# The last two tiles' results summed by token on TensorE, with the closing part inside each branch on the number of tiles

## The chip, the cores and the metric

One core of a Trainium2 chip runs the whole program. The metric is the device time of one execution in microseconds, median of the runs. Below, the engines are TensorE (PE; its weight loads are listed as PEld), VectorE (DVE), ScalarE (ACT), GpSimd (POOL) and SyncE (SP), which here issues nearly all plain transfers; a "q" behind the name is the engine's sequencer or queue.

## The reference, cut to what matters

```
B, S, D, F = 4, 256, 128, 512                  # 1024 tokens in 4 batches
s0, s1 = relu(x @ swi[0]) @ swo[0], relu(x @ swi[1]) @ swo[1]
eo     = relu(x @ wi[label[b]]) @ wo[label[b]] # per batch, 5 to choose from
w      = softmax(relu(concat(eo, s0, s1)[:, 0] @ g1) @ g2)   # from each batch's first token
X      = eo * w[0] + s0 * w[1] + s1 * w[2]

logits = X @ Wg + bg                           # 8 experts
topv, topi = top_k(logits, 2);  p = softmax(topv)
out = X
for e in range(8):                             # for both choices k of a token
    xs = X * p[k]
    y  = (silu(xs @ W1[e]) * (xs @ W3[e])) @ W2[e]
    out += where(topi[k] == e, y, 0)
result = x + out
```

So each of 1024 tokens makes two pairs (token, expert), 2048 pairs in all, and a token's result is x + X plus the outputs of its two pairs.

## The kernel before, in words

The kernel has two halves. In the first, the four batches go one after the other through the three feed-forward branches, the gate, the routing logits and the choice of two experts. For each pair a slot is worked out, so that an expert's pairs lie together, and GpSimd scatters the pair's row (128 values of X, the pair's number in column D, its weight in column D + 1; `ROW` is D + 4, so two columns are unused) into a DRAM tensor `slot_rows`. Each expert's last tile is filled up with rows from `pad`, whose pair number is `NOWHERE` = 2048.

In the second half the slots are worked through in tiles of 128 slots, each with one expert's weights. How many tiles there are depends on the data: at most `TILES` = 23, at least `ALWAYS` = 17; with these inputs it is 20, numbered 0 to 19. Tiles 0 to 3 are written out (`HEAD`), tiles 4 to 15 run in a hardware loop of 2 x 6 steps, and from tile 16 on each engine goes through nested branches on the number of tiles (`others`): if the tile is the last one, `finish`, otherwise a `step` and the next branch. Only one of the branches' ends is taken, and each holds its own copy of `finish`.

A tile takes these steps. SyncE loads 128 rows of `slot_rows` into one of six buffers `slot_x`. TensorE transposes them, ScalarE and VectorE split them in a high and a low part (`slot_x_hi`, `slot_x_lo`), TensorE multiplies by W1 and W3 (three products each), ScalarE takes silu (L549), VectorE multiplies (`gated_hidden`, L815 copies the pair numbers, L817 multiplies), TensorE transposes the result (L1072), ScalarE copies it (L553), and TensorE multiplies by W2 (`slot_down`, L1081, four products into `y_ps`, which are `banks[1]` and `small` in turn). Then VectorE copies the 128x128 result to one of three buffers `y_sb` (`copy_y`, L825), and GpSimd scatters it by pair number to a DRAM tensor `pair_out` (`store_pairs`, L441; numbers beyond the last are dropped). TensorE's order is: transpose of the next tile, hidden transpose of the tile before, W2 of the tile two before, W1 and W3 of the next. In `finish` it does the hidden transposes and W2 products that are left: of the last tile j, W2 of j - 2, j - 1 and j.

The closing part stands behind the branches. SyncE waits until the scatters of the last tiles have landed (L335, L338), loads `pair_out` back in four parts (`PARTS`), one per batch of 256 tokens (L350, 256 KB each), and stores the four batches of the result (L354). A token is row p and column t of a [128, 8] grid (token p * 8 + t of the pair tensors). VectorE adds each part's two pairs of a token to `base` (= x + X, which GpSimd has formed in L411 in place of `x_tok`): two adds per part (L884, L885), and each part's store waits for its second add.

```
sp.wait_ge(s_tab, 5)          # SyncE, ahead of the late tiles' loads:
late_row = row_of(EARLY)      # tile_row, written by VectorE in L807
used = count_used(sp)
```

This is the one place where the second half waits for the table of late tiles; TensorE has no tile to work on until the load of tile 5 behind it has landed. In the middle of the kernel the loads of W2 (L300) are the last of SyncE's weight loads; its next transfer is the load of tile 0, which waits for VectorE's table of early tiles (L733). At the very start GpSimd writes constants (memsets and iotas, L368) until its first real work, L420; later it also splits weights (L415).

## Time and profile before

| | |
|---|---|
| median of 3 runs | 134.11 us (132.25 to 134.4) |
| the profiled execution | 132.68 us, of which the profiled span is 130.8 us |
| TensorE busy | 112.1 us (86% of the span) |
| VectorE, ScalarE, GpSimd busy | 60.3, 65.7, 55.9 us |
| mean granted TensorE clock | 0.961 of full speed |
| scatters of pair results (L441) | 20, one per tile |

The profiled execution is one of several; the other 1.9 us of its time lie outside the span. All times in rows are from the span's start. Busy shares are means over stages with different limits; TensorE's 86% holds for the stages in front of the closing part, and the last three fortieths of the span show no TensorE work.

### The profile page before, as it was taken

What the parts mean: (1) busy time and instruction counts of PE and PEld (TensorE: products, weight loads), DVE (VectorE), ACT (ScalarE), POOL (GpSimd) and SP (SyncE); (2) the same over time, 40 slices, a digit from 0 to 9 for tenths busy, and PEclk for the clock granted to TensorE, in tenths of its full rate; (3) what the DMA queues carried; (4) which work ended last, traced back from release to release, by engine and by line L of the source; (5) the groups of instructions that cost most, each with busy time, mean ns of one, the idle gap of its engine ahead of it and who ended that gap; (6) DMA issues with size and microseconds to landing.
All of it is one profiled execution on the core that took longest, in us unless ns stands there. A gap on an engine that the chain in (4) does not pass through costs nothing.

```text
span 130.8 us, 2992 instructions
## 1 busy us (share of the span) xinstructions
PE 112.1 (86%) x854; PEld 101.6 (78%) x855; DVE 60.3 (46%) x221; ACT 65.7 (50%) x139; POOL 55.9 (43%) x71
## 2 busy tenths in 40 slices
PE   6898999999999899888985999999999999991000
PEld 6798999999999799766873998888999888890000
DVE  0500367525755634676980555333345543440063
ACT  3584578867845840177532654564556445530000
POOL 6230740389178758905833333332443333446000
PEclk9999999999999999999999999999999999999555
DMA  4999999999302001222422222111112000001373
GB/s 88 311 283 334 368 363 379 382 316 298 106 21 66 1 21 57 62 55 70 116 81 65 67 63 60 27 29 23 41 39 56 32 20 25 20 23 45 93 279 122
DMA packets 18434, 16.04 MB, mean 123 GB/s; under 512 B 2272, under 2 KB 14565, under 8 KB 18418
## 3 DMA queue, kind: packets, MB, share of 16 engines
q1 hardware_dynamic: 16976, 13.57, 34.1%
q0 software_dynamic: 1152, 2.13, 5.1%
q8 instruction: 9, 0.15, 0.4%
q10 hardware_dynamic: 290, 0.14, 0.4%
q14 instruction: 7, 0.06, 0.2%
HBM read 12.57 MB, written 3.52 MB: 123 GB/s over the span
## 4 chain that ended last, share of the span: by engine, by line
PE 61%; DMA 13%; DVE 10%; issue 5%; ACT 4%; POOL 3%; SPq 2%; POOLq 0%
PE cond_out L951 12%; PE bank L1072 6%; PE small L1081 5%; PE bank L1081 5%; PE cond_out L895 5%; PE cond_out L893 5%; PE cond_out L894 5%; PE bank L893 4%; DMA wi_raw<-slot_rows 3%; DMA wi_raw<-pair_out 3%; PE bank L894 3%; PE bank L895 3%; DMA wi_raw<-in_L_cond_swi 3%; POOL slot_rows L406 2%; DMA slot_rows<-rows,slot_u 2%
## 5 line engine op out<-in xcount | busy, mean ns | idle before, releaser
L441 POOL DMA_INDIRECT pair_out<-y_sb,pair_no x20 | 19.7, 983 | 35.2 <-DVE y_sb L825 32.8
L951 PE MATMUL cond_out<-h_sb,wo_sb 128*128 128x128 f32 x192 | 24.6, 279 | 0.3 <-ACT h_sb L481 0.3
L406 POOL DMA_INDIRECT slot_rows<-rows,slot_u x16 | 16.2, 1011 | 19.5 <-DVE slot_u L698 15.9
L951 PEld LDWEIGHTS cond_out<-h_sb,wo_sb 128*128 128x128 f32 x192 | 22.7, 192 | 0.7 <-issue 0.5
L549 ACT ACTIVATE h_sb<-cond_out,wi_raw 128x512 f32<-128x512 f32 x20 | 13.7, 686 | 18.1 <-PE cond_out L895 18.1
L893 PE MATMUL cond_out<-w_hi,slot_xlo 128*128 x40 | 17.5, 437 | 0.0
L811 DVE TENSOR_TENSOR slot_xlo<-tokens_ps,slot_xhi 128x128 fp32r<-128x128 f32 x18 | 5.2, 289 | 24.3 <-ACT slot_xhi L545 24.3
L481 ACT ACTIVATE h_sb<-bank 128x512 f32<-128x512 f32 x22 | 13.0, 598 | 6.0 <-PE bank L895 5.3
L895 PE MATMUL cond_out<-w_hi,slot_xhi 128*128 x40 | 15.8, 396 | 0.0
L894 PE MATMUL cond_out<-w_lo,slot_xhi 128*128 x40 | 15.7, 391 | 0.0
L817 DVE SCALAR_TENSOR_TENSOR h_sb<-cond_out,wi_raw,h_sb 128x512 f32<-128x512 f32 x20 | 14.8, 740 | 0.0
L553 ACT ACTIVATE h_sb<-bank 128x512 f32<-128x512 f32 x20 | 11.9, 597 | 5.1 <-PE bank L1072 5.0
L893 PE MATMUL bank<-xT_hi,wi_lo 128*128 128x256 f32 x44 | 13.5, 308 | 0.8 <-DVE wi_lo L615 0.7
L1072 PE MATMUL bank<-wg_ident,h_sb 128*128 128x128 f32 x80 | 12.2, 274 | 0.4 <-issue 0.4
L894 PE MATMUL bank<-xT_lo,wi_hi 128*128 128x256 f32 x44 | 12.4, 282 | 0.0
L895 PE MATMUL bank<-xT_hi,wi_hi 128*128 128x256 f32 x44 | 12.4, 282 | 0.0
L1072 PEld LDWEIGHTS bank<-wg_ident,h_sb 128*128 128x128 f32 x80 | 9.2, 141 | 2.3 <-DVE h_sb L817 0.8
L1081 PE MATMUL small<-w_sb,h_sb 128*128 x80 | 10.7, 276 | 0.0
L1081 PE MATMUL bank<-w_sb,h_sb 128*128 x80 | 10.6, 275 | 0.0
L1081 PEld LDWEIGHTS small<-w_sb,h_sb 128*128 128x128 f32 x80 | 9.7, 192 | 0.1
L1081 PEld LDWEIGHTS bank<-w_sb,h_sb 128*128 128x128 f32 x80 | 9.7, 192 | 0.0
L415 POOL TENSOR_TENSOR w_lo<-w_raw,w_hi 128x1024 fp32r<-128x1024 f32 x4 | 9.5, 2368 | 0.1
(129 smaller groups left out, 180.0 us busy)
## 6 DMA issues: line engine op xcount, KB each, us to landing
w_raw<-in_L_ffn_W SPq DMA_DIRECT2D x16, 256.0 KB, 4.9
w_sb<-in_L_ffn_W SPq DMA_DIRECT2D x8, 256.0 KB, 5.8
wi_raw<-slot_rows SPq DMA_DIRECT2D x20, 66.0 KB, 1.9
wi_raw<-in_L_cond_wi SPq DMA_DIRECT2D x4, 256.0 KB, 4.5
wo_sb<-in_L_cond_wo SPq DMA_DIRECT2D x4, 256.0 KB, 5.7
wi_raw<-pair_out SPq DMA_DIRECT2D x4, 256.0 KB, 3.9
wi_raw<-in_L_cond_swi SPq DMA_DIRECT2D x2, 256.0 KB, 3.5
wo_sb<-in_L_cond_swo SPq DMA_DIRECT2D x2, 256.0 KB, 4.2
```

Of the source, the lines that this page charges most:

```text
L406: pool.indirect_dma_start(slot_rows[:, :], bass.IndirectOffsetOnAxis(slot_u[:, r:r + 1], 0), rows[:, r, :], None).then_inc(s_rows_out[u == ...
L441: pool.indirect_dma_start(pair_out[:, :], bass.IndirectOffsetOnAxis(pair_no[:, j % STEPS:j % STEPS + 1], 0), y_sb[:, j % OUTS, :], None, b ...
L481: A(h_sb[:, q, p * KP * S:(p + 1) * KP * S], hidden_bank(g)[:, :], ACT.Relu).then_inc(s_relu, 1)
L549: A(act1[:, p, :], u1_ps[p], ACT.Silu, scale=slot_x[:, i, D + 1:D + 2]).then_inc(s_silu, 1)
L553: A(hidT[:, p, :], hT_ps[:, :], ACT.Copy).then_inc(s_hTc, 1)
L817: V.scalar_tensor_tensor(hid[:, p, :], u3_ps[p], slot_x[:, i, D + 1:D + 2], act1[:, p, :], ALU.mult, ALU.mult).then_inc(s_mul, 1)
L893: mm(o, lhs[1], rhs[0], start=start, stop=False)
L894: mm(o, lhs[0], rhs[1], start=False, stop=False)
L895: return mm(o, lhs[0], rhs[0], start=False, stop=stop)
L951: ins = mm(o, wo_sb[:, wi_of(u, q), k, :], h_sb[:, q, k * S + h * P:k * S + (h + 1) * P], start=(k == 0), stop=(k == KC - 1))
L1072: ins = tr(hT_ps[:, k * P:(k + 1) * P], hid[:, p, k * P:(k + 1) * P], ident[:, :])
L1081: ins = mm(y_ps[p][:, 0:D], hidT[:, p, k * P:(k + 1) * P], w, start=(k == 0), stop=(k == KC - 1))
```

## The change

The results of the last two tiles, j - 1 and j, don't go through `pair_out`. VectorE copies them to `last_y` instead of `y_sb` (`keep_y`), and TensorE sums them by token: for each of the 8 columns t of tokens, a 128x128 matrix with a one where the slot's token is the column's token p (`one_hot`) is multiplied by `last_y`, for both tiles into the same PSUM block `last_ps`. VectorE makes `one_hot` by comparing `token_no` (an iota of all 1024 token numbers, the same in each partition) with a token number that now travels with each slot's row in column D + 2 (`mark_tokens`), and it adds `last_ps` to `base` in four parts (`add_last`). The pairs of these two tiles stay zero in `pair_out`, for which SyncE clears the whole tensor, 1 MB, behind the loads of W2. GpSimd leaves out the last two scatters, and SyncE waits for those up to j - 2. `last_y` and `one_hot` lie in `wo_sb`, `token_no` in `w13_raw`, `last_ps` in `cond_out`, all free by then. As the number of tiles decides which tiles are the last two, the closing parts of SyncE and VectorE stand inside each branch, and TensorE's summing products in each `finish`.

```diff
--- before.py
+++ after.py
@@ -175,6 +175,11 @@
         y_sb = sb("y_sb", [P, OUTS, D])
         pair_no = sb("pair_no", [P, STEPS], U32)
 
+        last_y = wo_sb.rearrange("p s k d -> p (s k d)")[:, 2 * T:2 * T + 2 * D].rearrange("p (i d) -> p i d", d=D)
+        last_ps = [cond_out[:, i // 2, (i % 2) * BANK:(i % 2) * BANK + TPB * D].rearrange("p (t d) -> p t d", d=D)
+                   for i in range(B)]
+        token_no = w13_raw[:, 0, :]
+        one_hot = wo_sb.rearrange("p s k d -> p (s k d)")[:, 0:2 * T].rearrange("p (i t) -> p i t", t=T)
         pairs_sb = wi_raw[:, 0:2 * TOPK, :].rearrange("p r (c d) -> p (r c) d", d=D)
         pair_of = pairs_sb.rearrange("p (t k) d -> p t k d", k=TOPK)
         slot_x = wi_raw[:, 2 * TOPK:, :].rearrange("p t f -> p (t f)")[:, 0:STEPS * ROW].rearrange("p (t c) -> p t c", c=ROW)
@@ -198,6 +203,7 @@
         PARTS = [(TPB * b, TPB * (b + 1)) for b in range(B)]
         s_back = [sem(f"pairs_loaded{i}") for i in range(len(PARTS))]
         s_out = sem("out_stored")
+        s_zero, s_tno, s_hot, s_keep, s_acc = sem("pairs_cleared"), sem("token_numbers_ready"), sem("one_hot_ready"), sem("last_y_kept"), sem("last_tiles_summed")
 
         s_pool, s_const, s_pad = sem("pool_step"), sem("constants_ready"), sem("pad_ready")
         s_w13l, s_base = sem("w13_lo_ready_gpsimd"), sem("base_ready")
@@ -291,7 +297,7 @@
                 c = load_chosen_wi(b)
                 load_w13(b - 1)
                 load_chosen_wo(b, c)
-            sp.wait_ge(s_pad, 2)
+            sp.wait_ge(s_pad, 3)
 
             sp.dma_start(slot_rows[E * REGION:, :], pad[:, :]).then_inc(s_fill, 16)
             for e in range(B - 1, E):
@@ -299,6 +305,9 @@
             for e in range(E):
                 sp.dma_start(w2_sb[:, e, :].rearrange("p (k d) -> p k d", d=D),
                              W2[e].rearrange("(k p) d -> p k d", p=P)).then_inc(s_w2, 16)
+
+            sp.dma_start(pair_out.rearrange("(p r) d -> p r d", r=PAIRS),
+                         pad[:, 0:D].unsqueeze(1).to_broadcast([P, PAIRS, D])).then_inc(s_zero, 16)
 
             def row_of(j):
                 return sp.value_load(tile_row[0:1, bass.ds(j, 1)], min_val=0, max_val=SLOT_ROWS - P)
@@ -334,24 +343,31 @@
             def wait_stored(j):
                 sp.wait_ge(s_pair[j % OUTS], 16 * (j // OUTS + 1))
 
+            back = pair_out.rearrange("(p r) d -> p r d", r=PAIRS)
+            o = out.rearrange("b (p t) d -> p b (t d)", t=TPB)
+
+            def closing():
+                for i, (a, b) in enumerate(PARTS):
+                    sp.dma_start(pairs_sb[:, TOPK * a:TOPK * b, :], back[:, TOPK * a:TOPK * b, :]).then_inc(s_back[i], 16)
+                for i in range(B):
+                    sp.wait_ge(s_res, i + 1)
+                    sp.dma_start(o[:, i, :], x_of_batch[:, i, :]).then_inc(s_out, 16)
+
             def wait_others(j):
-                with sp.If(used > j):
+
+                if j + 2 == TILES:
+                    closing()
+                    return
+                with sp.If(used < j + 3):
+                    closing()
+                with sp.Else():
                     wait_stored(j)
-                    if j + 1 < TILES:
-                        wait_others(j + 1)
+                    wait_others(j + 1)
                 sp.end_ifs()
 
-
-            for j in range(ALWAYS - OUTS, ALWAYS):
+            for j in range(ALWAYS - 2 - OUTS, ALWAYS - 2):
                 wait_stored(j)
-            wait_others(ALWAYS)
-            back = pair_out.rearrange("(p r) d -> p r d", r=PAIRS)
-            for i, (a, b) in enumerate(PARTS):
-                sp.dma_start(pairs_sb[:, TOPK * a:TOPK * b, :], back[:, TOPK * a:TOPK * b, :]).then_inc(s_back[i], 16)
-            o = out.rearrange("b (p t) d -> p b (t d)", t=TPB)
-            for i in range(B):
-                sp.wait_ge(s_res, i + 1)
-                sp.dma_start(o[:, i, :], x_of_batch[:, i, :]).then_inc(s_out, 16)
+            wait_others(ALWAYS - 2)
             sp.wait_ge(s_out, 16 * len(PARTS))
 
         @block.gpsimd
@@ -375,6 +391,7 @@
             pool.memset(pad[:, :], 0.0).then_inc(s_pad, 1)
             pool.wait_ge(s_pad, 1)
             pool.memset(pad[:, D:D + 1].bitcast(I32), NOWHERE).then_inc(s_pad, 1)
+            pool.memset(pad[:, D + 2:D + 3], float(NOWHERE)).then_inc(s_pad, 1)
 
             link(pool.memset(earlier[:, :], 1.0))
             pool.affine_select(out=earlier[:, :], in_=earlier[:, :], compare_op=ALU.is_gt, fill=0.0, base=0,
@@ -395,6 +412,8 @@
             for u in range(NU):
                 r = rows[:, TOPK * TPB * u:TOPK * TPB * (u + 1), D].bitcast(I32)
                 count(r.rearrange("p (t k) -> p t k", k=TOPK), [[TOPK, TPB], [1, TOPK]], start=TOPK * TPB * u, mult=PAIRS)
+                r = rows[:, TOPK * TPB * u:TOPK * TPB * (u + 1), D + 2]
+                count(r.rearrange("p (t k) -> p t k", k=TOPK), [[1, TPB], [0, TOPK]], start=TPB * u, mult=NT)
 
             assert (B, E) == (4, 8)
 
@@ -442,11 +461,16 @@
                                         y_sb[:, j % OUTS, :], None, bounds_check=TOPK * T - 1,
                                         oob_is_err=False).then_inc(s_pair[j % OUTS], 16)
 
-            for j in range(TILES):
-                if j < ALWAYS:
+            pool.wait_ge(s_w13h, 2 * E)
+            pool.wait_ge(s_w13ld, 4)
+            pool.iota(token_no.rearrange("p (t q) -> p t q", q=P), pattern=[[1, NT], [NT, P]], base=0, channel_multiplier=0,
+                      allow_small_or_imprecise_dtypes=True).then_inc(s_tno, 1)
+            pool.wait_ge(s_zero, 16)
+            for j in range(TILES - 2):
+                if j < ALWAYS - 2:
                     store_pairs(j)
                 else:
-                    with pool.If(used > j):
+                    with pool.If(used > j + 2):
                         store_pairs(j)
                     pool.end_ifs()
                 if j == HEAD:
@@ -748,7 +772,7 @@
             wi_lo_of(1)
             x_lo(1)
             x_lo(2)
-            dve.wait_ge(s_const, 11 + NU)
+            dve.wait_ge(s_const, 11 + 2 * NU)
 
             def gate(u):
                 gate_input(u)
@@ -854,10 +878,42 @@
             for j in range(3, HEAD):
                 step(0, j)
 
+            def add_last(i):
+                a, b = PARTS[i]
+                dve.wait_ge(s_acc, i + 1)
+                link(V.tensor_tensor(base[:, a:b, :], base[:, a:b, :], last_ps[i], ALU.add))
+
+            def closing():
+
+                done = steps[0]
+                dve.wait_ge(s_base, 2)
+                for i in range(B - 1):
+                    add_last(i)
+                for i, (a, b) in enumerate(PARTS):
+                    if i == 1:
+                        add_last(B - 1)
+                    dve.wait_ge(s_back[i], 16)
+                    part = slice(a, b)
+                    link(V.tensor_tensor(res[:, part, :], base[:, part, :], pair_of[:, part, 0, :], ALU.add))
+                    V.tensor_tensor(res[:, part, :], res[:, part, :], pair_of[:, part, 1, :], ALU.add).then_inc(s_res, 1)
+                steps[0] = done
+
+            def mark_tokens(j, i):
+                V.tensor_scalar(one_hot[:, i, :], token_no, slot_x[:, j % STEPS, D + 2:D + 3], None, ALU.is_equal).then_inc(s_hot, 1)
+
+            def keep_y(j, i):
+                dve.wait_ge(s_td, j + 1)
+                V.tensor_copy(last_y[:, i, :], y_ps[j % 2][:, 0:D]).then_inc(s_keep, 1)
+
             def finish(j):
+                dve.wait_ge(s_tno, 1)
+                mark_tokens(j - 1, 0)
                 gated_hidden(j, j % 2, j % STEPS)
-                for k in range(j - 2, j + 1):
-                    copy_y(0, k)
+                copy_y(0, j - 2)
+                mark_tokens(j, 1)
+                keep_y(j - 1, 0)
+                keep_y(j, 1)
+                closing()
 
             def others(j):
 
@@ -876,13 +932,6 @@
                     step(n, HEAD + i)
             used = count_used(dve)
             others(ALWAYS - 1)
-
-            dve.wait_ge(s_base, 2)
-            for i, (a, b) in enumerate(PARTS):
-                dve.wait_ge(s_back[i], 16)
-                part = slice(a, b)
-                link(V.tensor_tensor(res[:, part, :], base[:, part, :], pair_of[:, part, 0, :], ALU.add))
-                V.tensor_tensor(res[:, part, :], res[:, part, :], pair_of[:, part, 1, :], ALU.add).then_inc(s_res, 1)
 
         @block.tensor
         def _(pe):
@@ -974,7 +1023,7 @@
             def route(u):
                 pe.wait_ge(s_yT, u + 1)
                 if u == 0:
-                    pe.wait_ge(s_const, 11 + NU)
+                    pe.wait_ge(s_const, 11 + 2 * NU)
                 else:
                     pe.wait_ge(s_row, 2 * u)
                 for t in range(TPB):
@@ -1112,6 +1161,16 @@
                 transpose_h(j, j % 2)
                 slot_down(j - 1, (j - 1) % 2, expert[i - 1])
                 slot_down(j, j % 2, expert[i])
+                pe.wait_ge(s_hot, 2)
+                pe.wait_ge(s_keep, 1)
+                for part, (a, b) in enumerate(PARTS):
+                    for t in range(a, b):
+                        mm(last_ps[part][:, t - a, :], one_hot[:, 0, t * P:(t + 1) * P], last_y[:, 0, :], start=True, stop=False)
+                        if t == 0:
+                            pe.wait_ge(s_keep, 2)
+                        ins = mm(last_ps[part][:, t - a, :], one_hot[:, 1, t * P:(t + 1) * P], last_y[:, 1, :],
+                                 start=False, stop=True)
+                    ins.then_inc(s_acc, 1)
 
             def others(j, expert, i):
 
```

## Rows read from the trace of the kernel before

**Rows 1.** Chain that ended last, 112 to 131: start us, us, what.
```profile
114.75 0.91 PE small L1081 x8
...
116.81 0.62 POOL pair_out L441
...
119.50 2.15 DMA pair_out<-y_sb,pair_no
...
121.84 0.34 SPq L350
...
122.75 4.22 DMA wi_raw<-pair_out
...
128.24 0.42 DVE x_tok L885
```

**Rows 2.** Instructions in order, 112 to 131: start, us, engine, line, operation [idle before].
```profile
112.97 0.29 DVE L825 COPY y_sb<-bank 128x128 f32<-128x128 f32 x1
...
114.38 0.15 DVE L815 COPY pair_no<-wi_raw 128x1 uint32<-128x1 uint32 x1 [1.11 <-ACT h_sb L549]
...
115.68 0.29 DVE L825 COPY y_sb<-small 128x128 f32<-128x128 f32 x1 [0.49 <-PE small L1081]
...
117.09 0.29 DVE L825 COPY y_sb<-bank 128x128 f32<-128x128 f32 x1 [1.11 <-PE bank L1081]
118.12 0.29 DVE L825 COPY y_sb<-small 128x128 f32<-128x128 f32 x1 [0.74 <-PE small L1081]
...
126.08 0.42 DVE L884 TENSOR_TENSOR x_tok<-x_tok,wi_raw 128x256 f32<-128x256 f32 x1
...
126.99 0.42 DVE L884 TENSOR_TENSOR x_tok<-x_tok,wi_raw 128x256 f32<-128x256 f32 x1
...
127.79 0.42 DVE L884 TENSOR_TENSOR x_tok<-x_tok,wi_raw 128x256 f32<-128x256 f32 x1
```

**Rows 3.** Line L441, all 20 scatters: from issue to landing.
```profile
DMA to landing us min/median/max: 2.1/2.3/3.5
```

**Rows 4.** Line L441, 116 to 118 alone, the scatter of tile 17.
```profile
DMA to landing us min/median/max: 3.5/3.5/3.5
```

**Rows 5.** DMA queues, 118 to 119.5: packets, MB, share of 16 engines.
```profile
q8 instruction: 1, 0.02, 3.8%
```

**Rows 6.** Groups by line and shape: operation xcount | busy us, mean ns | idle before.
```profile
L619 DVE TENSOR_TENSOR w_lo<-w_raw,w_hi 128x1024 fp32r<-128x1024 f32 x4 | 4.8, 1219 | 1.3 <-ACT w_hi L474 1.3
```

**Rows 7.** Stretches: us, busy (instructions) of PE, PEld, DVE, ACT, POOL; PEclk, DMA, GB/s.
```profile
118.20:120.60 2.40, 0.00 (x0) 0.00 (x0) 0.21 (x1) 0.00 (x0) 1.96 (x2) 1.00 0.19 61
120.60:131.00 10.40, 0.00 (x0) 0.00 (x0) 3.22 (x8) 0.00 (x0) 0.00 (x0) 0.50 0.46 155
```

**Rows 8.** GpSimd's instructions in order of time, whole span.
```profile
2.43 0.14 POOL L368 IOTA expert_no<- 128x8 f32 x1
...
2.72 0.16 POOL L368 IOTA tile_no<- 1x23 f32 x1
...
8.56 1.27 POOL L420 TENSOR_TENSOR wi_lo<-wi_raw,wi_hi 128x512 fp32r<-128x512 f32 x1 [4.46 <-ACT wi_hi L470]
...
51.66 2.36 POOL L415 TENSOR_TENSOR w_lo<-w_raw,w_hi 128x1024 fp32r<-128x1024 f32 x1
...
63.85 0.97 POOL L406 DMA_INDIRECT slot_rows<-rows,slot_u  x1 [0.30 <-issue]
64.85 0.74 POOL L411 TENSOR_TENSOR x_tok<-rows,x_tok 128x256 f32<-128x256 f32 x1
```

**Rows 9.** SyncE's queue in order of time: the eight loads of W2.
```profile
21.78 9.52 SPq L300 DMA_DIRECT2D w_sb<-in_L_ffn_W  x8
```

**Rows 10.** SyncE's waits: line, for whom: us in total, times, longest.
```profile
SPq L304 <- DVE tile_row L733: 19.1, 1, 19.1
```

**Rows 11.** VectorE's instructions in order of time, 63.9 to 67.3.
```profile
64.35 0.61 DVE L798 TENSOR_SCALAR tile_exp<-tl_exp 1x18 int32<-1x18 f32 x1
...
67.04 0.17 DVE L807 TENSOR_SCALAR tile_row<-tl_row 1x18 int32<-1x18 f32 x1
```

## The prediction

> **What bounds the kernel now.** I read the chain of waits of the closing part first, then the order of time around it, then the landings of the pair stores, because everything that the change touches late in the kernel lies behind the last tiles. The chain shows a serial tail [rows 1]: tile 17's product ends at 115.66 us, VectorE copies it (115.68 [rows 2]), GpSimd issues its scatter at 116.81, and then the scatters of tiles 18 and 19, the last at 119.50. That one lands 2.15 later, at 121.65. Only then does SyncE issue the four loads of the stored pairs (first at 121.84); the third lands at 126.97, and VectorE's add for it starts at 126.99 [rows 2]; the last add starts at 128.24 and ends at 128.66, and 2.1 us later the span is over. The last product, tile 19's, is done when its copy starts at 118.12 [rows 2]; from there to the span's end at 130.8 TensorE has no work. So these 12.7 us are bound by the last scatter's landing, then the loads, then the adds, then the last store.
>
> **The change, part by part.**
>
> *The wait that goes.* SyncE waits for tile 17's scatter instead of tile 19's; tiles 18 and 19 don't go through memory. Tile 17's scatter needs only its copy at 115.68, which doesn't move (below), so it is issued at 116.81 as now. The median scatter lands 2.3 after its issue [rows 3], which gives 119.11; then the loads start 121.65 - 119.11 = 2.54 earlier, since SyncE does the same between landing and first load (0.19: a wait, a comparison and a branch). In this execution, however, that very scatter took 3.5 [rows 4]: nothing waited for it. In the same 1.5 us one packet of instructions moved [rows 5], 3.8% of 16 engines, or 0.91 us of one engine. I put the 3.5 down to that neighbour. Ends: 2.1 (the best of the 20) and 3.5. I take the median, because the largest of the 20 is this one scatter's and its neighbour need not fall there again; the late end costs 1.2.
>
> *VectorE in front of the tail.* Two marks are added, each comparing 1024 token numbers with a slot's token. The trace has no such instruction. The nearest row has the same number of elements and one input more: L619, 1.22 [rows 6]; from below a one-tile copy, 0.29 [rows 2]. I take 1.22. The mark for tile 18 stands behind the copy that ends at 113.26 (112.97 + 0.29), where VectorE is idle for 1.11 until 114.38 [rows 2]. It pushes the next step of VectorE by 0.1, and behind that step VectorE waits 0.49 for tile 17's product [rows 2]; so tile 17's copy is untouched. Without this hole it would cost its whole 1.22. The mark for tile 19 stands behind that copy, 115.97 to 117.19, where VectorE waits 1.11 for tile 18's product anyway, until 117.09 [rows 2]. The copies of tiles 18 and 19 stay, into another buffer; the last ends at 118.4 (118.12 + 0.29).
>
> *TensorE.* It adds 16 products for 8 blocks of tokens, two per block. A tile's four such products (L1081) are 8 records in 0.91 us [rows 1], 0.114 each, two records a product. So 32 records, 3.65 us. They begin when the last copy is there, at about 118.5, less the two records of the first product, which need only tile 18. Each of the four parts takes 8 records, 0.91: the third is complete at 118.5 + 22 x 0.114 + 0.2 of latency = 121.2, the fourth at 122.1 (the latency is an estimate). The granted clock is 1.00 until 120.6 now, 2.5 us past TensorE's last work, and 0.50 (1.2 of 2.4 GHz) after it [rows 7]; work that follows on at once finds the full clock. VectorE adds the first three parts to the base, 0.42 each by L884, an add of the same 128x256 with both inputs in SBUF [rows 2], so they are done by 121.65. Batch 0's first add, 0.80 ahead of batch 1's at 126.08 [rows 2], starts at 125.28 on the first load's landing; that becomes 122.7. All this lies beside the scatter and the load, with 1.0 us to spare; if the cover were gone, what exceeds it counts in full.
>
> *VectorE in the tail.* The fourth part's add is written between batch 0's two adds and batch 1's. It costs 0.42, some 0.45 with the wait for its own end. In the trace batch 1's first add starts at 126.08 and batch 2's at 126.99, where 0.80 would be the engine's own pace (126.99 to 127.79, batch 3's) [rows 2], so 0.11 of waiting absorbs part of it. Net 0.35 on the path; what is late next is VectorE itself, not the loads.
>
> *Ahead of the loops.* Four more iotas of 4 elements and a memset on GpSimd, 0.14 apiece at most by the iota of 8, take 0.7 in front of L420 at 8.56, where GpSimd waits 4.46 for ScalarE [rows 8]: nothing. SyncE puts a write of 1 MB of zeros behind the loads of W2. The eight loads of 256 KB took 9.52 to issue, so 1.19 apiece at the pace of the queue [rows 9]; 1 MB at that pace takes 4.8, from 31.3 to about 36. SyncE then has nothing to do until L733, a wait of 19.1 [rows 10], and the next transfers on its queue follow that wait. Its scatters of that time on the other queue are waited for only there too. Cost nothing; without this cover 4.8.
>
> *GpSimd at 65.6.* The iota of token numbers, 1024 elements, comes behind L411 (64.85 + 0.74) [rows 8]. Price: an iota of 8 takes 0.14, one of 23 takes 0.16 [rows 8], so 1.3 ns an element, 1.4 us as a bound in the middle; above, L415 with two inputs of 1024, 2.36 [rows 8]; below, the 0.16. Taking 1.4 it ends at 67.0. Tile 0's scatter may slip behind it; its buffer is next written by tile 3's copy, three tiles on. The other thing near is VectorE's L807 at 67.04, tile_row [rows 11], on which the load of a late tile and a stall of TensorE hang. I take nothing, and weigh it as a rival.
>
> **Sum.** -2.54 + 0.35 = **-2.19**, the rest 0. The profiled execution takes 132.68 with a span of 130.8; it would become 130.49. The median of the three runs, 134.11, is 1.43 above that execution and they reach from 132.25 to 134.4, so the same kernel moves by 2.15. Taken off the median, **131.9**, 1.6% faster. About 2% (2.68 us) is what a measurement of this kernel can tell from no change.
>
> **Rivals.**
> (a) *Late landing.* Tile 17's scatter, or one of the loads, again shares an engine with an instruction packet; more code is fetched late than now. Then 2.19 - 1.2 = 0.99: 133.1. For: it happened to just this scatter [rows 4, 5]. Against: half of the 20 land within 2.3 [rows 3].
>
> (b) *VectorE and GpSimd wait for each other.* L798 took 0.61 where L807, the same shape and operation, took 0.17; it began during GpSimd's scatter issue of 63.85 and ended at 64.96, 0.14 after that issue ended at 64.82 [rows 8, 11]. So some VectorE instructions wait for GpSimd. The Trainium skill, SBUF — State Buffer, section "Who interferes with whom", states that a copy or scalar operation of VectorE that reads and writes SBUF alone may take the port pair that it shares with GpSimd, and whichever starts second is blocked for the other's whole instruction; L798 agrees with it. In this kernel that means: an iota with the upper price runs from 65.6 to 68.0, and L807 at 67.04 waits up to 0.95, which TensorE's stall for the next tile passes on; and tile 19's mark, until 117.19 at most, overlaps tile 17's scatter from 116.81 and may hold it up 0.4. Together 1.35: 133.3. Against: at 1.3 ns an element the iota is over by 67.0.
>
> (c) *The sums become the bound.* At 1.2 GHz a record takes 0.228, the third part is ready at 123.7, the fourth at 125.5; the add of it ends at 126.0 and three batches follow, 0.80 + 0.80 + 0.88, to 128.5: a gain of 0.2, 133.9. Against: no idle time lies in front of them [rows 7].
>
> (d) *Slower: fetching the code of the branches.* The closing part stands in each of the branches. The block that TensorE jumps over when a tile is not the last grows from 64 rows (8 transposes and 24 products with as many weight loads) to 128. With 20 tiles three such blocks are passed. If each jump now waits for an instruction packet of 0.91 [rows 5], TensorE loses 2.7 and the kernel is 0.5 slower: 134.6. It decides from the third such wait on. The Trainium skill, Runtime: NRT & Kernel Launch, section "Instruction fetch mechanics", states that a taken branch whose target is outside the two pages at hand stalls until the target's page is fetched, which speaks against longer branches. The trace doesn't show such a stall so far: past the skipped blocks the copies of tiles 16 and 17 start 2.71 apart, 112.97 and 115.68 [rows 2].
>
> (e) *It doesn't do what it says:* the loads start when they do for another reason than the last scatters. Then only the added 0.35 is left: 134.5. The chain speaks against it, as the first load is issued 0.19 behind the last landing [rows 1].
>
> **How the numbers follow.** Forecast 0.63, (a) 0.14, (b) 0.07, (c) 0.05, (d) 0.07, (e) 0.04. Range: from 130.0 (the lowest run, 132.25, less 2.19, rounded) to 134.1 (131.9 with 1.2 for the late landing and 0.95 for the iota), which takes in (a), (b) and (c). Faster by over 2% needs 0.5 more than the forecast; with runs 2.15 apart I give it 0.25, all from the forecast's part. Slower by over 2% needs 4.9 of new waits, more than five packets: 0.05, from (d). Within 2%: 0.70, what is left of the forecast and the other rivals.
>
> **What the changed profile would show.** Right: first load of pairs issued at about 119.3, no scatter behind tile 17's, 32 new records of TensorE between 118.4 and 122.1 at clock 1.00, three adds before the first load lands and one behind batch 0, the last add 2.2 earlier. Wrong: if the scatter of tile 17 lands after 120, if the first add waits for TensorE, if L807 or the tile loads near 68 move, or if holes appear between tiles 16 and 19.

## The result, and the profile after

| | median of runs | ratio to before, 95% interval |
|---|---|---|
| before, 21 runs beside it | 133.75 us (132.25 to 134.9) | |
| changed, 21 runs | 132.52 us (131.2 to 134.69) | 0.9896 [0.9869, 0.9923] |

The changed kernel is 1.0% faster, 1.4 us by the ratio, which is within 2%. The ratio leaves out executions more than 1.5% above the fastest, and the first profile, 134.22 us with a span of 132.5, is of such a one; so the kernel ran again under the name after_again (131.22 us, span 129.5), and both profiles are read. Four points cut the span into stages; the starts are those of VectorE's tile_exp, its copy of tile 17's result and its last add:

| us | before | first profile after | after_again |
|---|---|---|---|
| start to tile_exp | 64.35 | 66.14 | 65.27 |
| tile_exp to tile 17's copy | 51.33 | 52.74 | 50.85 |
| that copy to the last add | 12.56 | 11.02 | 10.79 |
| last add to the end of the span | 2.6 | 2.6 | 2.6 |

Only the third stage holds what the change was to save: 1.54 and 1.77 us where 2.19 was forecast. The others move by up to 1.8 us from profile to profile, either way.

The chain of waits of after_again at the end (start, us, what) answers to [rows 1]:
```profile
116.12 0.30 DVE y_sb L849
...
117.25 2.32 DMA pair_out<-y_sb,pair_no
...
119.68 0.33 SPq L351
...
120.07 1.36 SPq L351
...
121.47 0.43 SPq L351
...
121.95 4.48 DMA wi_raw<-pair_out
...
126.45 0.44 DVE x_tok L897
...
126.91 0.42 DVE x_tok L898
```
No scatter stands behind tile 17's; it lands 2.32 after its issue, and the first load is issued 3.56 behind the copy. Before, that took 6.16 (121.84 - 115.68, [rows 1, 2]), so the loads start 2.60 earlier; 2.54 was forecast. But the chain now runs through the issue of the loads, one of 1.36. The line of those four issues, in after_again (nanoseconds, min/median/max), where before had 335/428/472:
```profile
L351 SPq DMA_DIRECT2D wi_raw<-pair_out x4: 334/804/1361, 119.7 to 121.9; - x4
```
and the DMA queues of after_again in the stretch from 120 to 121.5, where the long issue lies:
```profile
q8 instruction: 1, 0.02, 3.9%
```
From the start of the first to the end of the last the four issues took 1.81 before and 3.44 now. A packet moved beside the loads before, too (stretch from 121 to 122.5):
```profile
q8 instruction: 1, 0.02, 4.0%
```
Its record runs from 121.37 to 122.33. The first load was issued beside it in 0.335, and the second one's 0.472 ended 0.36 behind it; the other two met no packet. In after_again two packets fall among the loads, from 120.11 to 121.05 and from 121.86 to 122.75, and the issues of 1.36 and 1.18 end 0.37 behind them. The thirteen profiles after the change hold 20 issues of these loads of over 1 us, and each ends 0.36 to 0.39 behind the end of a packet.

VectorE in after_again, in order of time (idle before in brackets), answers to [rows 2]:
```profile
116.12 0.29 DVE L849 COPY y_sb<-small 128x128 f32<-128x128 f32 x1 [0.49 <-PE small L1130]
116.33 0.74 DVE L902 TENSOR_SCALAR wo_sb<-w_raw,wi_raw 128x1024 f32<-128x1024 f32 x1
117.52 0.29 DVE L906 COPY wo_sb<-bank 128x128 f32<-128x128 f32 x1 [0.45 <-PE bank L1130]
118.56 0.29 DVE L906 COPY wo_sb<-small 128x128 f32<-128x128 f32 x1 [0.74 <-PE small L1130]
119.95 0.42 DVE L884 TENSOR_TENSOR x_tok<-x_tok,cond_out 128x256 f32<-128x256 f32 x1 [1.10 <-PE cond_out L1171]
120.84 0.42 DVE L884 TENSOR_TENSOR x_tok<-x_tok,cond_out 128x256 f32<-128x256 f32 x1 [0.47 <-PE cond_out L1171]
121.73 0.42 DVE L884 TENSOR_TENSOR x_tok<-x_tok,cond_out 128x256 f32<-128x256 f32 x1 [0.47 <-PE cond_out L1171]
122.81 0.43 DVE L897 TENSOR_TENSOR x_tok<-x_tok,wi_raw 128x256 f32<-128x256 f32 x1 [0.65 <-DMA wi_raw<-pair_out]
...
123.61 0.41 DVE L884 TENSOR_TENSOR x_tok<-x_tok,cond_out 128x256 f32<-128x256 f32 x1
124.51 0.42 DVE L897 TENSOR_TENSOR x_tok<-x_tok,wi_raw 128x256 f32<-128x256 f32 x1 [0.49 <-DMA wi_raw<-pair_out]
...
126.45 0.43 DVE L897 TENSOR_TENSOR x_tok<-x_tok,wi_raw 128x256 f32<-128x256 f32 x1 [0.26 <-DMA wi_raw<-pair_out]
126.91 0.42 DVE L898 TENSOR_TENSOR x_tok<-x_tok,wi_raw 128x256 f32<-128x256 f32 x1
```
The mark takes 0.74 and fits its hole. The parts come 0.89 apart, and the third is added before the first load lands. The later brackets are new: VectorE waits 0.49 for a load even behind the fourth part's add of 123.61, and 0.26 ahead of batch 3. The stretch of the sums in after_again (columns as in [rows 7]) shows the full clock:
```profile
119.60:122.40 2.80, 2.80 (x27) 2.73 (x25) 1.26 (x3) 0.00 (x0) 0.00 (x0) 1.00 0.39 125
```
The first profile shows the second surprise, near 66 us. VectorE and GpSimd there, in order of time, which answers to [rows 8, 11]:
```profile
65.66 0.97 POOL L425 DMA_INDIRECT slot_rows<-rows,slot_u  x1 [0.30 <-issue]
...
66.14 2.27 DVE L822 TENSOR_SCALAR tile_exp<-tl_exp 1x18 int32<-1x18 f32 x1
66.65 0.75 POOL L430 TENSOR_TENSOR x_tok<-rows,x_tok 128x256 f32<-128x256 f32 x1
...
66.75 1.67 DVE L841 SCALAR_TENSOR_TENSOR h_sb<-cond_out,wi_raw,h_sb 128x512 f32<-128x512 f32 x1
67.34 1.05 POOL L466 IOTA w_raw<- 128x1024 f32 x1
```
tile_exp has 18 elements. It ends at 68.41, 0.02 behind the end of the iota (67.34 + 1.05); it sat through the end of a scatter's issue, an add and the iota, and VectorE's instructions behind it end only then. The same operation in after_again, where it got through ahead of the iota:
```profile
65.27 0.60 DVE L822 TENSOR_SCALAR tile_exp<-tl_exp 1x18 int32<-1x18 f32 x1
```
What followed in the first profile, by stretches (columns as in [rows 7]):
```profile
66.00:70.00 4.00, 1.96 (x12) 1.36 (x11) 3.71 (x13) 0.99 (x2) 2.96 (x4) 1.00 0.27 75
70.00:74.00 4.00, 3.98 (x17) 3.72 (x18) 0.60 (x2) 0.71 (x2) 0.51 (x2) 0.57 0.20 50
74.00:78.00 4.00, 4.00 (x30) 3.55 (x29) 1.46 (x5) 2.45 (x6) 1.65 (x2) 1.00 0.31 71
```
TensorE was busy for 1.96 of 4 us, and then for the next four its granted clock was 0.57, mostly the lower level of 1.2 GHz: 17 records took 3.98. Before, the stretch from 70 to 74 had clock 1.00.

### The profile page after: what moved, and what is told of

The parts are those of the page before. It is cut to its first block, busy times and chain, and to the rows that moved or that the text cites. A ratio compares the mean times of both kernels' runs of the same rounds, so it can differ in the third digit from the quotient of the medians.

```text
span 132.5 us, 3068 instructions
## 1 busy us (share of the span) xinstructions
PE 117.7 (89%) x886; PEld 106.9 (81%) x887; DVE 63.8 (48%) x227; ACT 65.7 (50%) x139; POOL 55.5 (42%) x75
## 4 chain that ended last, share of the span: by engine, by line
PE 60%; DMA 12%; DVE 9%; ACT 6%; issue 4%; SPq 4%; POOL 2%; POOLq 0%; ACTq 0%
PE cond_out L1000 11%; PE small L1130 7%; PE bank L1121 6%; PE cond_out L942 6%; PE cond_out L943 6%; PE cond_out L944 6%; PE bank L1130 5%; DMA wi_raw<-pair_out 3%; DMA wi_raw<-in_L_cond_wi 3%; PE bank L942 3%; PE bank L944 2%; PE bank L943 2%; POOL slot_rows L425 2%; DMA slot_rows<-rows,slot_u 2%; SPq L351 2%
## 5 line engine op out<-in xcount | busy, mean ns | idle before, releaser
L460 POOL DMA_INDIRECT pair_out<-y_sb,pair_no x18 | 17.7, 984 | 34.9 <-DVE y_sb L849 34.9
L835 DVE TENSOR_TENSOR slot_xlo<-tokens_ps,slot_xhi 128x128 fp32r<-128x128 f32 x18 | 5.9, 330 | 23.0 <-ACT slot_xhi L569 23.0
L841 DVE SCALAR_TENSOR_TENSOR h_sb<-cond_out,wi_raw,h_sb 128x512 f32<-128x512 f32 x20 | 15.8, 788 | 0.0
L1130 PE MATMUL small<-w_sb,h_sb 128*128 x80 | 11.5, 291 | 0.0
L1130 PEld LDWEIGHTS small<-w_sb,h_sb 128*128 128x128 f32 x80 | 10.6, 206 | 0.1
L498 ACT ACTIVATE w_hi<-w_raw 128x512 fp32r<-128x512 f32 x16 | 9.0, 620 | 3.0 <-DMA w_raw<-in_L_ffn_W 3.0
L942 PEld LDWEIGHTS bank<-xT_hi,wi_lo 128*128 128x128 f32 x44 | 8.4, 190 | 2.4 <-ACT h_sb L505 2.1
```

What stands on the lines that cost most here:

```text
L460: pool.indirect_dma_start(pair_out[:, :], bass.IndirectOffsetOnAxis(pair_no[:, j % STEPS:j % STEPS + 1], 0), y_sb[:, j % OUTS, :], None, b ...
L841: V.scalar_tensor_tensor(hid[:, p, :], u3_ps[p], slot_x[:, i, D + 1:D + 2], act1[:, p, :], ALU.mult, ALU.mult).then_inc(s_mul, 1)
L942: mm(o, lhs[1], rhs[0], start=start, stop=False)
L1130: ins = mm(y_ps[p][:, 0:D], hidT[:, p, k * P:(k + 1) * P], w, start=(k == 0), stop=(k == KC - 1))
```

## The experiments

The expectations name three theories. **1:** the iota, standing where it does, makes VectorE's tile_exp wait. **2** (with the variants 2b and 2c): instruction packets late in the kernel, fetched for the branches or behind them, take what the tail lacks. **3:** the first profile was a disturbed execution and nothing else.

**The changed kernel once more**, no edit.

> The changed kernel once more, as the base for its variants on the same chip. Theory 1 (the iota of token numbers at 67 us keeps VectorE's tile_exp instruction L822 waiting until the iota ends, which delays TensorE's next tile): ratio to the kernel before about 0.990, and the profile again shows L822 at over 2 us, ending with the iota. Theory 2 (the longer branches cost code fetches, seen as the second of the four loads taking 1.58 us to issue instead of 0.47): the same ratio, and again one of the four loads takes over 1 us to issue. Theory 3 (both sights are those of one disturbed execution; the gain is what the adds in the tail leave): the same ratio, L822 near 0.6 us and the four loads issued in under 2 us.

Measured: 132.25 us (131.22 to 134.37, 6 runs), ratio 0.9863 [0.9811, 0.9915]. The wait at tile_exp is gone in its profile and the long issues of the loads are not. So the first belongs to some executions and the second stays.

**The iota early** (iota_early), where GpSimd idles for another reason.
```diff
     lo_parts(0)
+    pool.wait_ge(s_w13l, 1)
+    pool.wait_ge(s_yT, 1)
+    pool.iota(token_no...).then_inc(s_tno, 1)
     scatter(0)
...
-    pool.iota(token_no...).then_inc(s_tno, 1)
```


> The iota of token numbers moved from behind the last add of GpSimd to the idle time ahead of its first scatter (about 19.5 us). Theory 1: L822 falls back to 0.6 us, TensorE's tiles start 1 to 1.5 us earlier, ratio to the kernel before 0.980 (0.976 to 0.983). Theories 2 and 3: 0.990 as the changed kernel.

Measured: 131.57 us (130.99 to 131.71, 6 runs), ratio 0.9823 [0.9781, 0.9865]. GpSimd in its profile, then VectorE's tile_exp:
```profile
19.15 1.04 POOL L447 IOTA w_raw<- 128x1024 f32 x1 [1.16 <-DVE yT L676]
...
64.72 0.80 DVE L822 TENSOR_SCALAR tile_exp<-tl_exp 1x18 int32<-1x18 f32 x1
```
The runs lie within 0.72 us, where the same call's changed kernel spread over 3.15; the two ratios' intervals overlap, so the gain over the changed kernel, some 0.4%, is not certain.

**The closing part once, behind the branches** (closing_outside), on SyncE, VectorE and TensorE.
```diff
-    with sp.If(used < j + 3):
-        closing()
-    with sp.Else():
+    with sp.If(used > j + 2):
         wait_stored(j)
...
     others(ALWAYS - 1)
+    closing()
```


> The closing parts of SyncE, VectorE and TensorE stand once, behind the branches, instead of inside each; what is executed is the same. Theory 2: the loads are issued at the pace of before, 0.45 us apiece, and the kernel is 0.7 to 1.2 us faster than the changed one, ratio to the kernel before about 0.982. Theories 1 and 3: no difference from the changed kernel, 0.990.

Measured: 134.62 us (132.96 to 136.51, 6 runs), ratio 1.0021 [0.9956, 1.0086], so 1.6% slower than the changed kernel beside it (1.0021 / 0.9863); theory 2 as put for this run falls. TensorE, then VectorE, in order of time in its profile, where the last copy starts at 120.31:
```profile
123.00 0.46 PE L1211 MATMUL cond_out<-wo_sb 128*128 128x128 f32 x2 [2.72 <-issue]
...
124.23 0.42 DVE L882 TENSOR_TENSOR x_tok<-x_tok,cond_out 128x256 f32<-128x256 f32 x1 [3.63 <-PE cond_out L1214]
```
The first product waits for nothing but its own issue for 2.72 us, which I put down to the jump over what is left of the tiles. But this wait is not in the chain that ended last (start, us, what):
```profile
119.00 3.50 DMA pair_out<-y_sb,pair_no
...
122.69 4.04 DMA wi_raw<-pair_out
...
126.82 0.44 DVE x_tok L895
```
Tile 17's scatter took 3.50 to land here, 1.18 more than in after_again, and the first three sums were added by 126.44, before the first load was there. From 120 to 125 this profile has two instruction packets. From tile 17's copy to the last add it took 12.25, 1.46 more than after_again. The profile also repeats the wait of tile_exp, 2.27, and prices it. Up to there the code is that of after_again: tile_exp starts at 65.18 against 65.27, but the third tile's copy at 75.12 against 73.23, so **1.98 us** are lost in between, with TensorE at clock 0.57 from 70 to 74 again. With these two losses in the profile, the run does not price the place of the closing part by itself.

**The fourth part's add ahead of batch 0** (adds_first).
```diff
-    for i in range(B - 1):
+    for i in range(B):
         add_last(i)
...
-        if i == 1:
-            add_last(B - 1)
```


> The add of the fourth part of the sums is moved ahead of batch 0's adds, so that all four stand in front of the first load's landing. If VectorE's adds bound the tail, as forecast (0.35 us net on the path), it is 0.3 us faster than the changed kernel, ratio 0.987. If the loads bound it (theory 2), no difference: 0.990. If the fourth sum is late, batch 0 waits for it and it is slower.

Measured: 133.79 us (132.1 to 137.29, 6 runs), ratio 0.9937 [0.9868, 1.0005]; no gain over the changed kernel (0.9863), though 0.35 us is less than these intervals can tell. The profile of after_again tells more: VectorE waits 0.49 for a load behind the add, so it is hidden where it was.

**The iota early, more runs** (iota_early2), the same kernel as iota_early.

> The variant with the early iota again, as the base of this call. Theory 1 (the iota behind VectorE's tile_exp instruction is what scatters the changed kernel's times): ratio to the kernel before 0.978 to 0.986, runs within 1.5 us of each other. Rival: the earlier narrow spread was chance, runs spread over 3 us. In its profile two of the four loads of pairs take over 1 us to issue.

Measured: 131.15 us (130.19 to 133.8, 12 runs), ratio 0.9909 [0.9864, 0.9954] to a before of 133.2 in 30 runs. The ratio misses the expected 0.978 to 0.986, and one run at 133.8 widens the range to 3.61 us, which the rival had. The other eleven are at 131.89 or below; seven of the changed kernel's 21 runs, in another call, are above 133.3. That the early iota narrows the spread is likely by this, not shown.

**TensorE held at the end** (exit_held): iota_early with one more wait, so that TensorE can't leave the branch before the last load has landed.
```diff
         ins.then_inc(s_acc, 1)
+    pe.wait_ge(s_back[B - 1], 16)
```


> Early iota, and TensorE waits at the end of each finish until the fourth load of pairs has landed, so that it leaves the branches later. Theory 2b (a fetch of instructions that TensorE's exit from the branches starts holds up SyncE's issue of the loads, by 1 to 1.2 us for each of two): the four loads are issued in 1.8 us instead of 3.4 to 4.2, the last adds start about 1 us earlier, ratio to the early iota's 0.992. Rival (the fetches are other engines', or the loads are slow to issue for a different reason): the issue takes 3.4 us or more as before, no difference. Rival 2: the fetches move to the stores and the end comes no earlier.

Measured: 131.75 us (130.4 to 132.7, 12 runs), ratio 0.9942 [0.9901, 0.9984]. One long issue of a load is gone (0.335, 1.652, 0.434 and 0.432, in all 2.99 including the gaps). The DMA queues of its profile from 127 to 131.5 show where the packets went:
```profile
q8 instruction: 2, 0.03, 3.1%
```
By their records one comes beside the last stores, from 128.13, and one behind the last instruction, from 131.16; the time is no better than that of iota_early2 beside it. In exit_held_adds_first they come late too, from 126.98 and 130.05. That the packets move with TensorE's leaving points to TensorE as the one that fetches them; the records don't name the owner. One packet stays among the loads, and the load that it holds up for 1.65 is in the chain: it lands at 125.86, and VectorE's adds follow from 125.95 without a further wait.

**Both of these edits** (exit_held_adds_first).

> The same and the fourth part's add ahead of batch 0's. If theory 2b holds, the loads come at the pace of the kernel before and VectorE's adds bind in the tail: 0.3 us less than with the exit held alone. If the loads bind: no difference.

Measured: 131.52 us (131.0 to 132.58, 12 runs), ratio 0.9949 [0.9906, 0.9991]: nothing beyond iota_early.

**The 16 products twice** (sums_twice): iota_early with each part's products issued a second time into the same place.
```diff
+    pe.wait_ge(s_keep, 2)
+    for part, (a, b) in enumerate(PARTS):
+        for t in range(a, b):
+            mm(last_ps[part]..., one_hot[:, 0, ...], last_y[:, 0, :], start=True, stop=False)
+            mm(last_ps[part]..., one_hot[:, 1, ...], last_y[:, 1, :], start=False, stop=True)
     for part, (a, b) in enumerate(PARTS):
```


> Early iota, and TensorE does the 16 products twice, first once without their results being used (32 records more, 3.65 us by the forecast). If the sums lie beside the scatter and the first load with about 1.0 us to spare, as forecast, it is 2.4 to 2.8 us slower than the early iota alone (ratio to it 1.02) and the first add of a loaded part waits for TensorE. If the cover is larger than thought, because the loads come late, less: 1.5 to 2 us.

Measured: 139.01 us (138.1 to 139.47, 6 runs), ratio 1.0498 [1.043, 1.0566]: far more than the products, which are 3.65 by their records. The chain of its profile shows the rest:
```profile
108.98 2.00 issue
110.98 0.33 PE tokens_ps L1102
...
114.02 2.04 issue
116.06 0.32 PE tokens_ps L1102
```
and VectorE's copies and first add there, in order of time:
```profile
112.67 0.29 DVE L849 COPY y_sb<-small 128x128 f32<-128x128 f32 x1
...
117.75 0.29 DVE L849 COPY y_sb<-bank 128x128 f32<-128x128 f32 x1
...
128.16 0.42 DVE L884 TENSOR_TENSOR x_tok<-x_tok,cond_out 128x256 f32<-128x256 f32 x1 [4.96 <-PE cond_out L1177]
```
Between two tiles TensorE now waits 2.0 us, in two of the three places where it skips the block for "this is the last tile", and the copies stand 5.08 apart instead of 2.82. In the changed kernel one such place shows a step of this kind: copies at 110.31 and 113.40, 3.09 apart, 0.27 more than usual (iota_early 2.97, exit_held 3.26). An instruction packet moved from 108.17 to 109.54, beside the first wait; during the second, from 114.02 to 116.06, none did. No packet fell among the loads here, and their four issues took 0.335, 0.421, 0.433 and 0.432.

**The iota twice as long** (iota_doubled), in its late place, over two rows of which one is not used.
```diff
-    pool.iota(token_no..., pattern=[[1, NT], [NT, P]], ...)
+    pool.iota(w13_raw[:, 0:2, :]..., pattern=[[0, 2], [1, NT], [NT, P]], ...)
```


> The changed kernel with an iota of 2048 elements in place of 1024, late as in the change; what it writes besides is used by nobody. Theory 1 (whenever VectorE's tile_exp instruction does not get in ahead of the iota it waits for its end): L822 takes either 0.2 to 0.8 us or about 3.3 us in the profile, never 2.3, and the runs spread further than the changed kernel's (over 4 us), the median 0.3 to 1.0 us above it. Rival (the 2.27 us were a different wait): L822 at 0.6 or 2.3 us and the changed kernel's times.

Measured: 133.41 us (131.04 to 134.43, 6 runs), a range of 3.39 us where over 4 was expected; the changed kernel did not run beside it, so the times settle nothing. GpSimd and VectorE in its profile, in order of time:
```profile
68.51 1.94 POOL L466 IOTA w_raw<- 128x2048 f32 x1
...
69.48 1.01 DVE L831 TENSOR_SCALAR tile_row<-tl_row 1x18 int32<-1x18 f32 x1
```
tile_exp was ahead of the iota this time (0.23 us), and tile_row waited instead, to 70.49, 0.04 behind the iota's end at 70.45. So an iota in this place can catch either of the two.

**The zeros twice** (zeros_twice): iota_early with a second 1 MB, to a spare tensor, on SyncE behind the first.
```diff
+    sp.dma_start(spare..., pad[:, 0:D]...).then_inc(s_spare, 16)
...
     pool.wait_ge(s_zero, 16)
+    pool.wait_ge(s_spare, 16)
```


> Early iota, and SyncE writes a second 1 MB of zeros, to a tensor of its own, behind the first. As forecast, the write is hidden behind SyncE's wait of 19 us for the table of early tiles: ratio to the kernel before as the early iota, 0.982 to 0.991, and L741 and the first tile load no later. Rival: the writes slow the scatters of that time and the loads of W2, 0.5 us or more are lost per MB: ratio 0.990 to 0.996.

Measured: 131.38 us (130.63 to 132.37, 6 runs), ratio 0.9855 [0.9794, 0.9915], as iota_early. SyncE's longest wait in its profile (in total, times, longest) answers to [rows 10]:
```profile
SPq L317 <- DVE tile_row L762: 14.9, 1, 14.9
```
14.9 us of cover are left with two writes, 18.2 with one (after_again), 19.1 with none.

**Loads of batches 1 and 3 by ScalarE** (two_queues), on top of iota_early.
```diff
-    for i, (a, b) in enumerate(PARTS):
+    for i, (a, b) in list(enumerate(PARTS))[0::2]:
         sp.dma_start(pairs_sb..., back...).then_inc(s_back[i], 16)
...
+    for i, (a, b) in list(enumerate(PARTS))[1::2]:
+        act.dma_start(pairs_sb..., back...).then_inc(s_back[i], 16)
```


> Early iota, and ScalarE issues the loads of batches 1 and 3 in its finish, SyncE only those of batches 0 and 2. Theory 2c (what a fetch of instructions costs in the tail is SyncE's issue alone): the four loads are issued within 1 to 2 us instead of 3.4 to 4.2 and batch 1's adds follow batch 0's without waiting; last adds 0.5 us earlier, ratio to the early iota's 0.996. Rival (the fetch holds up every issue of plain transfers): ScalarE's issues take over 1 us as well, no difference.

Measured: 131.67 us (130.99 to 132.34, 6 runs), ratio 0.987 [0.9814, 0.9926]: no gain. The lines of SyncE's and of ScalarE's two issues, in nanoseconds:
```profile
L351 SPq DMA_DIRECT2D wi_raw<-pair_out x2: 336/995/1654, 120.0 to 120.4; - x2
...
L605 ACTq DMA_DIRECT2D wi_raw<-pair_out x2: 365/1018/1671, 120.0 to 120.4; - x2
```
Both second issues, begun at 120.4 on two engines, took 1.65 and 1.67. From 120 to 122 one instruction packet moved, by its record from 120.35 to 121.71, and the two issues end 0.38 and 0.39 behind it. So it is not SyncE's own code that is late: one packet holds up both.

**The same with the fourth add first** (two_queues_adds_first).

> The same with the fourth part's add ahead of batch 0's. If the loads no longer bind, the add's 0.35 us of the forecast come back: 0.3 us less than with two queues alone. If they still bind: no difference.

Measured: 131.59 us (130.89 to 133.38, 6 runs), ratio 0.9853 [0.9795, 0.9911]. No difference again.

## Why the prediction came out as it did

The forecast was 2.19 us less, 1.6%; measured were 1.4 (1.0 to 1.75 by the interval). Of the 0.8 between them the tail behind the landing holds 0.48 by after_again (0.83 less the forecast 0.35); the rest lies in front of tile 17's copy, at the iota and in what stands under Open, and no run divides it.

**The wait that goes** held: 2.60 us measured for 2.54, with the landing at 2.32 where 2.3 was taken. **Sums and marks** held in their place: a part per 0.89 us at clock 1.00, ready ahead of the first load; the mark took 0.74 and the iota 1.04, so the bounds of 1.22 and 1.4 were too high, without effect.

**The term that was mis-sized is the tail behind the landing.** I forecast that it would lose 0.35, to VectorE's fourth add, with VectorE next on the path. It lost 0.83 in after_again (2.60 - 1.77). VectorE's fourth add is not what is next: VectorE waits for a load behind it, and the issue of the loads grew from 1.81 to 3.44, in iota_early to 4.20, and stays at 1.76 where no packet fell (sums_twice). The fourth add moved to another place shows no gain in three kernels. Rival (a) named the neighbour, an instruction packet, but put it on an engine of the landing; in after_again it sits on the issue, and only closing_outside shows the late landing, 3.50, again. The kernel before had such a packet too, so what is new is when the packets fall, and in after_again that two fall among the loads. Two edits meant to take them off (exit_held, two_queues) left one among the loads and didn't shorten the kernel, so what the packets cost in all stays an estimate: the 0.83 less what the add still takes.

**"The rest 0" missed at the iota.** Rival (b) was right in its mechanism, and I weighed it on the wrong instruction: tile_exp comes first, and it waits not for the iota alone but for the scatter's issue, the add and the iota in one run, 2.27. I priced it at up to 0.95; with TensorE's idle time and the lower clock behind it, it costs 1.98 in closing_outside. It happens in two of the five profiles with the iota of 1024 or more in its late place, so it belongs to some executions and not to every one. What decides isn't shown: tile_exp began 0.48 and 0.49 us into the scatter's issue in those two, and 0.50 into it in after_again and before, where it got through at the issue's end. The Trainium skill, SBUF — State Buffer, section "Who interferes with whom", has the second to start blocked for the first one's whole instruction; the ends at 68.39 and 68.41, and at 70.45 and 70.49, agree with it, and the first run shows that several instructions of GpSimd in a row can pass before VectorE gets its turn.

**Rival (d)** did not decide the change, at 0 to 0.44 us in one place, but it is there, and steep: 2.0 us for two of three skips once 16 products more stand in the block, and 2.72, outside the chain, where the sums are reached by a jump. The Trainium skill, Runtime: NRT & Kernel Launch, section "Instruction fetch mechanics", says that a taken branch to code that isn't at hand stalls until it is fetched. The packet from 108.17 beside the first wait of sums_twice, and one from 120.48 to 121.54 beside that of closing_outside, agree with it; beside the second wait of sums_twice no packet moved. So the fetch as the cause of these waits is argued, not shown.

**Zeros and marks** cost nothing, as forecast. Rivals (c) and (e) fall by the clock and by the 2.60.

**Open.** Tile_exp starts at 64.6 to 66.8 in the thirteen later profiles and at 64.35 in the one of before. Between 48 and 62 us the landings of a scatter and of a tile's load in the chain, 2.39 and 2.05 before, are 3.06 and 2.48 in after_again. TensorE waits 0.65 for the loads of the first tiles before, and 0.75 to 2.25 in the thirteen later profiles. In ten of these an instruction packet of 0.02 MB moves beside the tile's load, which takes 2.25 to 3.18; in the other three, and before, none does, and it takes 1.79 to 2.39. There is one profile of before, so whether the change has part in this isn't known; a second write of zeros made it no later (zeros_twice: 64.63).

Three of the late starts go with a lower clock of TensorE, and not with the iota. In exit_held, where the iota stands early, the stretch behind those waits reads (columns as in [rows 7]):
```profile
57.00:61.00 4.00, 4.00 (x21) 2.90 (x20) 2.42 (x16) 3.05 (x8) 0.00 (x0) 0.57 0.13 34
```
The granted clock is 0.57 there in adds_first too, and 0.79 from 57 to 65 in iota_doubled; in the other eleven profiles it is 1.00. Tile_exp starts at 65.94, 66.20 and 66.79 in these three, and at 65.80 at the latest in the rest but the first, 66.14. So the changed kernel's spread has a second source, which the early iota doesn't take away.

The version to take is iota_early: 131.57 and 131.15 us, 1.8% and 0.9% under before in two calls.

## What to carry to other kernels

A new GpSimd instruction is not free because GpSimd idles: look for VectorE's small operations near it, and put it where they don't meet it. When a wait before a group of transfers is cut, look at the issue of the transfers next, and for instruction packets beside it. Where to put code that is run once at a data-dependent end must be measured both ways: behind the branches TensorE waited 2.72 us for it, though outside the chain, and inside a block that other passes skip, the price of a skip rose from at most 0.44 to 2.0 us with 16 products more.

## What the runs showed of the hardware

An instruction packet in flight (0.02 MB) can hold up the issue of plain transfers on SyncE and ScalarE alike: 0.43 us became 1.1 to 1.8, once 2.0 (the third load of closing_outside), and all 20 such issues end 0.36 to 0.39 us behind the packet. It does not hold up every one: the first of four loads took 0.335 beside a packet before (121.84), and issues during which a packet began 0.31 and 0.39 us after their start took 0.434 (iota_doubled, after_again). An iota of 1024 elements in each of 128 partitions took 1.04 us and one of 2048 took 1.94. Behind some 2 us of idling in a stretch of 4, TensorE's granted clock was 0.57 in the next one in two profiles; in a third (iota_doubled, 1.70 us busy from 70 to 74) it stayed at 1.00. From 53 to 57 TensorE was busy for 2.32 us in exit_held and 2.23 in after_again; then the clock was 0.57 in the one and 1.00 in the other.
